# Second self attention of a transformer kernel: projection and attention in one stage, first maxima beside the projection, scores by pairs of heads in 64-row tiles with the maximum as a product of its own

## The diff under test

The two stages become one, `quad_attention(nc, core, name, given, q_dram, k_dram, out)`. The units are taken in an order that finishes the first group's batch and heads after four of them; beside the 12 other units and the 16 value tiles stand 48 of the 81 items (maxima and one transpose) that come ahead of step 0, and 33 follow. GpSimd now takes the low parts, and VectorE takes the high parts and half of the bf16 copies. A group is two tiles of 64 rows with two heads each: a score is now, for a pair of heads in the two row tiles, a product of ones with the maximum's rows and a product of k with q accumulated on it, and ScalarE takes two exponentials of 128x1024 per step. A maximum item is now one product into one of three banks, reduced as 128x512. Loads wait for the stores in the same stage. The bytes loaded are the same, in 16 transfers of 16 rows x 2 heads a group where there were 8 of 16 rows x 4 heads.

```diff
-def quad_attention(nc, core, name, q_dram, k_dram, values, q_narrow, k_narrow, out):
...
+def quad_attention(nc, core, name, given, q_dram, k_dram, out):
...
     SC = HD16 ** -0.5
+    TILES, SIDE = 2, P // 2
     HALVES = S // 512
     PER = HALVES * BT
     GROUPS = B * H16 // QUAD
     STEPS = GROUPS * PER
-    RING, SLOTS_OF_PROBS = 3, 3
-    HL = 4 * HD16
-    PEAKS = BT * HALVES * 2
-    AHEAD = PEAKS + 8
+    BANKS, SLOTS_OF_PROBS = 3, 3
+    PEAKS = BT * HALVES * QUAD
+    AHEAD = PEAKS + 16
     PEAK, TURN, FOLD = "peak", "turn", "fold"
...
+        b, c, y = g // 4, g // 2 % 2, g % 2
+        return b, c, y
+
+    def head_of(g, i, tile):
+        b, c, y = place(g)
+        return b * H16 + GH * c + GH // 2 * tile + 2 * y + i
...
+    units = []
+    for b in range(B):
+        for c in range(DC):
+            for m in range(QB // B):
+                units += [(c, QB // B * b + m), (DC + c, QB // B * b + m)]
+    FIRST_UNITS = 2 * QB // B
+    UNITS = len(units)
...
-        g, s, x, pair = m // PEAKS, m % PEAKS // 4, m % 4 // 2, m % 2
-        work_at[-1 if m < AHEAD else (m - AHEAD) // 2].append((PEAK, g, s, x, pair))
+        g, s, x, i, tile = m // PEAKS, m % PEAKS // 8, m % 8 // 4, m % 4 // 2, m % 2
+        work_at[-1 if m < AHEAD else (m - AHEAD) // 4].append((PEAK, g, s, x, i, tile))
...
-            work_at[PER * (g - 1) + PER - (AHEAD - PEAKS) // 2].append((TURN, g))
+            work_at[PER * (g - 1) + PER - (AHEAD - PEAKS) // 4].append((TURN, g))
         else:
-            work_at[-1].insert(PEAKS + 2, (TURN, 0))
-        work_at[min(PER * (g + 1) + 2, STEPS)].append((FOLD, g))
+            work_at[-1].insert(PEAKS + 4, (TURN, 0))
+    for part in range(GROUPS * HALVES):
+        work_at[min(BT * (part + 1) + 2, STEPS)].append((FOLD, part))
...
+    first = list(work_at[-1])
+    beside = {}
+    for j in range(FIRST_UNITS, UNITS):
+        beside[j], first = first[0:2], first[2:]
+    for t in range(NT):
+        n = 1 + t % 2
+        beside[UNITS + t], first = first[0:n], first[n:]
...
+        q = st.sb("q", [P, 2, TILES, S], F32R)
+        k = st.sb("k", [P, 2, TILES, S], F32R)
+        max_rows = st.sb("max_rows", [P, 2, TILES, S], F32R)
+        ones2 = st.sb("ones2", [P, P], F32R)
+        side, parity = st.sb("side", [P, 2]), st.sb("parity", [P, 2])
...
-        probs = st.sb("probs", [P, SLOTS_OF_PROBS, QUAD, 512])
+        max_parts = st.sb("max_parts", [QUAD * BT, 2, P], F32R)
+        probs = st.sb("probs", [P, SLOTS_OF_PROBS, 2, TILES, 512])
+        flat = probs[:].rearrange("p n i r s -> p (n i r) s")
+        WHOLES = 4
+        whole = flat[:, 0:WHOLES, :]
+        high, low = flat[:, 4:6, :].bitcast(F32R), flat[:, 6:8, :].bitcast(F32R)
         sums = st.sb("sums", [P, HALVES, 512])
-        rsum = st.sb("rsum", [P, BT, QUAD])
-        score_ps = st.ps("score_ps", [P, RING, 512])
+        rsum = st.sb("rsum", [P, 4, 2, 2])
+        score_ps = st.ps("score_ps", [P, 2, TILES, 512])
         sums_ps = st.ps("sums_ps", [P, 512])
-        shared_ps = st.ps("shared_ps", [P, 2, 2, 512])
...
+        shared_ps = st.ps("shared_ps", [P, BANKS, 512])
...
+            for j, (c, m) in enumerate(units):
+                dst = q_dram if c < DC else k_dram
+                b, x = m // (QB // B), (m % (QB // B)) * 512
+                n0 = b * H16 + (c % DC) * GH
+                for part, (src, ready, sent) in enumerate(((high, high_done, high_out), (low, low_done, low_out))):
+                    sp.wait_ge(ready, j + 1)
+                    sp.dma_start(dst[part, n0:n0 + GH, :, x:x + 512].rearrange("h w s -> (h w) s"),
+                                 src[:, j % 2, :].bitcast(F32)).then_inc(sent[j % 2], 16)
+            for u in range(2):
+                sp.wait_ge(high_out[u], 16 * UNITS // 2)
+                sp.wait_ge(low_out[u], 16 * UNITS // 2)
...
-                n = heads_of(g)
                 if g >= 2:
-                    sp.wait_ge(score_done, QUAD * PER * (g - 1))
-                for i, (q_part, k_part) in enumerate(((0, 0), (0, 1), (1, 0), (1, 1))):
+                    sp.wait_ge(score_done, 2 * PER * (g - 1))
+                for n, (q_part, k_part) in enumerate(((0, 0), (0, 1), (1, 0), (1, 1))):
                     for dst, src, part in ((q, q_dram, q_part), (k, k_dram, k_part)):
-                        sp.dma_start(dst[i * HD16:(i + 1) * HD16, u, :, :].bitcast(F32),
-                                     src[part, n[0]:n[-1] + 1:2, :, :].rearrange("h w s -> w h s")
-                                     ).then_inc(loaded[u], 16)
+                        for tile in range(TILES):
+                            row, of = SIDE * tile + n * HD16, head_of(g, 0, tile)
+                            sp.dma_start(dst[row:row + HD16, u, :, :].bitcast(F32),
+                                         src[part, of:of + 2, :, :].rearrange("i w s -> w i s")
+                                         ).then_inc(loaded[u], 16)
...
-                for r in range(2):
-                    sp.dma_start(q[HL + r:HL + r + 1, u, :, :].rearrange("o h s -> o (h s)").bitcast(F32),
-                                 max_rows[:, r, :].bitcast(F32)).then_inc(max_loaded[u], 16)
+                for tile in range(TILES):
+                    for part in range(2):
+                        row = SIDE * tile + part
+                        sp.dma_start(max_rows[row:row + 1, u, :, :].rearrange("o i s -> o (i s)").bitcast(F32),
+                                     max_parts[2 * BT * tile:2 * BT * (tile + 1), part, :].bitcast(F32)
+                                     ).then_inc(max_loaded[u], 16)
...
+            pool.memset(side[:], 0.0).then_inc(masks_done, 1)
+            pool.wait_ge(masks_done, 1)
+            for x in range(4):
+                pool.memset(side[32 * x:32 * (x + 1), x % 2:x % 2 + 1], 1.0).then_inc(masks_done, 1)
+
+            def take_low(j):
+                pool.wait_ge(high_done, j + 1)
+                if j >= 2:
+                    pool.wait_ge(low_out[j % 2], 16 * (j // 2))
+                pool.tensor_tensor(low[:, j % 2, :], whole[:, j % WHOLES, :], high[:, j % 2, :].bitcast(F32),
+                                   ALU.subtract).then_inc(low_done, 1)
+
+            for j in range(UNITS):
+                if j == FIRST_UNITS:
+                    pool.memset(values[:, 0:H16, :, :], 0.0).then_inc(cleared, 1)
+                if j == 2 * FIRST_UNITS:
+                    pool.memset(values[:, H16:2 * H16, :, :], 0.0).then_inc(cleared, 1)
+                take_low(j)
+            pool.wait_ge(cleared, 2)
+            pool.memset(values[:, :, :, HD16:HD16 + 1], 1.0).then_inc(cleared, 1)
+            for t in range(NT):
+                b, c = t // BT, t % BT
+                of = values[:, b * H16:(b + 1) * H16, c, 0:HD16]
+                pool.wait_ge(bank_read, UNITS + t + 1)
+                pool.tensor_tensor(of, of, v_bias[:].rearrange("p (h w) -> p h w", w=HD16), ALU.add).then_inc(v_biased, 1)
...
+                bank = shared_ps[:, used % BANKS, :]
+                if used >= BANKS:
+                    pe.wait_ge(shared_read, used - BANKS + 1)
                 if item[0] == PEAK:
-                    _, g, s, x, pair = item
-                    b, c, odd = place(g)
-                    for i in range(2):
-                        r = 2 * pair + i
-                        rows = slice(32 * r, 32 * (r + 1))
-                        at = b * S + s * P
-                        done = pe.matmul(two[:, i, :], q_narrow[rows, c, at:at + P],
-                                         k_narrow[rows, odd, c, b * S + x * 512:b * S + (x + 1) * 512],
-                                         start=True, stop=True, tile_position=(32 * r, 0))
+                    _, g, s, x, i, tile = item
+                    b, c, y = place(g)
+                    rows = slice(SIDE * tile, SIDE * (tile + 1))
+                    at = b * S + s * P
+                    done = pe.matmul(bank, q_narrow[rows, y, c, at:at + P],
+                                     k_narrow[rows, i, c, b * S + x * 512:b * S + (x + 1) * 512],
+                                     start=True, stop=True, tile_position=(SIDE * tile, 0))
                 elif item[0] == TURN:
                     pe.wait_ge(minus_ready, item[1] + 1)
-                    done = pe.transpose(two[0:QUAD * BT, 0, 0:P], minus_max[:], core.ident[:])
+                    done = pe.transpose(bank[0:QUAD * BT, 0:P], minus_max[:], core.ident[:])
                 else:
-                    pe.wait_ge(sums_copied, HALVES * (item[1] + 1))
-                    for s in range(BT):
-                        done = pe.transpose(two[:, s // 4, s % 4 * P:(s % 4 + 1) * P],
-                                            sums[:, s // 4, s % 4 * P:(s % 4 + 1) * P], core.ident[:])
+                    part = item[1]
+                    pe.wait_ge(sums_copied, part + 1)
+                    for s in range(4):
```

(216 more changed lines are left out.)

174 lines of the change are left out of this document (36 added, 138 removed).

## What the kernel has to compute

```python
def _L1_ffn_ref(x, ln1_g, ln1_b, w_qkv, b_qkv, w_o, b_o, ...):
    D = 256
    H = 16
    DK = D // H
    B, S, _ = x.shape                       # 2, 1024
    h = _layernorm(x, ln1_g, ln1_b)
    qkv = h @ w_qkv + b_qkv
    q, k, v = jnp.split(qkv, 3, axis=-1)
    q = q.reshape(B, S, H, DK)
    k = k.reshape(B, S, H, DK)
    v = v.reshape(B, S, H, DK)
    scores = jnp.einsum('bqhd,bkhd->bhqk', q, k) / np.sqrt(DK)
    attn = jax.nn.softmax(scores, axis=-1)
    o = jnp.einsum('bhqk,bkhd->bqhd', attn, v).reshape(B, S, D)
    x = x + o @ w_o + b_o
    ...
```

## Baseline

| | |
|---|---|
| time, median of 3 runs | 2579.84 us (2577.67 to 2583.59) |
| span of the profiled execution | 2574.2 us |
| PE, DVE, ACT, POOL busy in the span | 84%, 50%, 42%, 25% |
| first projection product of the second self attention | 918.05 us |
| last store of a unit issued / last value tile read | 952.01 us / 963.46 us |
| loads of q and k for groups 0 and 1 issued | 964.96 to 972.32 us |
| first maximum taken / first score product | 965.44 us / 1014.06 us |
| last score product / end of the last output of the stage | 1379.79 us / 1385.32 us |
| landing of a load of k, shortest, median, longest | 6.3, 14.0, 31.5 us |
| PE busy and granted clock, 950 to 1000 us | 30.36 us of 50, 0.67 |
| PE, DVE, ACT busy and granted clock, 1150 to 1200 us | 48.94, 42.76, 36.77 us of 50, 1.00 |

### One profiled run, no edit

One profiled execution on the slowest core, in us unless ns is written; L12 is line 12 of the kernel. 1 busy time (PEld: TensorE's weight loads), 2 busy tenths in 40 slices (PEclk: granted clock), 3 DMA queues, 4 the chain that ended last, 5 costly groups with the idle time before them and its releaser, 6 DMA issues. The chain is left out here.

```text
span 2574.2 us, 36290 instructions
## 1 busy us (share of the span) xinstructions
PE 2169.1 (84%) x12218; PEld 1293.4 (50%) x12219; DVE 1290.8 (50%) x2485; ACT 1078.4 (42%) x2195; POOL 645.0 (25%) x562
## 2 busy tenths in 40 slices
PE   5899999982867976999998599994958999676886
PEld 3333333351853541333334499993348999532554
DVE  5655555246136568888853300004660540355785
ACT  3424444430322631777775244442623444325111
POOL 1228888840421041000000122220002222120111
PEclk9999999995987986999999799997979999878898
DMA  2000000002640045234220766642047566300000
GB/s 67 5 1 9 14 14 14 22 26 81 207 128 1 1 152 66 34 46 56 35 34 26 263 202 202 200 145 88 1 165 265 196 197 201 121 11 1 1 1 33
DMA packets 141678, 214.34 MB, mean 83 GB/s; under 512 B 39648, under 2 KB 97692, under 8 KB 141548
## 3 DMA queue, kind: packets, MB, share of 16 engines
q1 hardware_dynamic: 131276, 186.10, 26.3%
q0 software_dynamic: 9696, 26.49, 2.7%
q10 hardware_dynamic: 576, 0.07, 0.0%
HBM read 182.00 MB, written 30.15 MB: 82 GB/s over the span
## 5 line engine op out<-in xcount | busy, mean ns | idle before, releaser
L2896 PE MATMUL experts_up_ps<-experts_rowT,experts_w 128*128 128x128 f32 x2864 | 340.4, 277 | 0.0
L2896 PEld LDWEIGHTS experts_up_ps<-experts_rowT,experts_w 128*128 128x128 f32 x2864 | 332.3, 194 | 0.2
L1828 ACT ACTIVATE heads_probs<-heads_score_ps 128x512 f32<-128x512 f32 x512 | 267.8, 602 | 141.7 <-PE heads_score_ps L1768 141.7
L1844 DVE TENSOR_REDUCE heads_part_max<-heads_shared_ps 128x2 f32<-128x1024 f32 x256 | 300.1, 1221 | 52.7 <-PE heads_shared_ps L1746 51.8
L3060 DVE TENSOR_TENSOR experts_y<-experts_down_ps,experts_b_now 128x256 f32<-128x256 f32 x78 | 33.1, 425 | 490.3 <-PE experts_down_ps L2906 490.1
L1331 POOL TENSOR_TENSOR core_xT<-core_xT,heads_probs 128x1024 f32<-128x1024 f32 (+1 forms) x112 | 264.1, 2358 | 24.7 <-ACT heads_probs L1504 11.0
L2964 ACT ACTIVATE experts_hT<-experts_up_ps,experts_b_now 128x128 f32<-128x128 f32 x624 | 208.6, 368 | 84.8 <-PE experts_up_ps L2896 66.5
L1543 DVE TENSOR_REDUCE heads_part_max<-heads_shared_ps 128x1 f32<-128x512 f32 x256 | 164.5, 686 | 146.5 <-PE heads_shared_ps L1373 146.3
L2845 POOL DMA_INDIRECT y_dram<-experts_y,experts_index x101 | 102.1, 1011 | 451.1 <-DVE experts_y L3060 407.3
L1504 ACT ACTIVATE heads_probs<-heads_score_ps 128x1024 f32<-128x1024 f32 x128 | 131.2, 1025 | 177.5 <-PE heads_score_ps L1400 176.2
L1768 PE MATMUL heads_score_ps<-heads_q,heads_k 66*128 66x512 f32 x512 | 187.8, 447 | 4.0 <-ACT heads_probs L1828 4.0
(11 more groups left out here) (564 smaller groups left out, 3228.4 us busy)
## 6 DMA issues: line engine op xcount, KB each, us to landing
experts_w<-in_L_ffn_W SPq DMA_DIRECT2D x39, 1024.0 KB, 4.6
experts_w<-in_L_ffn_w SPq DMA_DIRECT2D x39, 1024.0 KB
experts_w<-in_L_ffn_W SPq DMA_DIRECT2D x23, 512.0 KB
experts_w<-y_dram SPq DMA_DIRECT2D x20, 512.0 KB, 6.8
experts_b_now<-in_L_ffn_b SPq DMA_DIRECT2D x78, 128.0 KB
heads_q<-l_queries SPq DMA_DIRECT2D x32, 256.0 KB, 12.2
heads_k<-l_keys SPq DMA_DIRECT2D x32, 256.0 KB, 14.0
l1f_w<-in_L_ffn_W SPq DMA_DIRECT2D x8, 1024.0 KB, 10.7
```

The costliest lines, as they stand in the source:

```text
L1828: act.activation(probs[:, t % SLOTS_OF_PROBS, r, :], score_ps[:, i % RING, :], ACT.Exp, scale=SC).then_inc(exp_done, 1)
L1844: dve.tensor_reduce(part_max[:, g % 2, 2 * pair:2 * pair + 2, s, x], two, AX.X, ALU.max).then_inc(shared_read, 1)
L2896: done = pe.matmul(up_ps[:, f % 4, 0:SLOT], w1_sb[:, u, c, f * P:(f + 1) * P], rowT[:, u % 2, c, :], start=(c == 0), stop=(c == DC - 1))
```

## A guess before measuring

It took idle ScalarE during VectorE's first maxima, then full TensorE with VectorE just behind, as bounds; 16 us front, 10 and 9 us steps make 35, some 3 more from barrier and fold, giving 2542 us, range 2523 to 2563.

## Measured

Run time went up by 0.54%.

The changed kernel took 2588.13 us (median of 15 runs, 2579.95 to 2592.33) where the kernel before, on the same chips, took 2577.67 (median of 15). The ratio on record is 1.0054, with a 95% interval of 1.004 to 1.0069. By it the changed kernel is slower by about 14 us (the two medians differ by 10.5), not faster by 38. The profiled execution has a span of 2590.6 us.

What follows compares the result with a forecast made beforehand.

Steps and rivals of the forecast that it cites:

- the front: Ahead of the first score: early maxima beside the projection bring the first score at about 997 instead of 1014, 16 us saved.
- the steps with maxima: In 108 of the 128 steps: about 2.55 us a step, 0.09 less each, 10 us saved.
- the stage's ends: At the barrier and the shorter last fold: some 3 us more saved.
- the overlap: In steps with maxima: TensorE's 2.45 us and VectorE's 2.4 us, both tight, fit a step of about 2.55 us.
- The way to slower that the prediction named: In 108 steps: each reduce holds a bank, TensorE's queue stalls; step 3.0 us, total about 2594; chance of slower 0.09.
- The steps without maxima: In the 20 steps without maxima: from 2.61 to about 2.15 us by two exponentials of 1.02, 9 us saved.
- the loads end last: In the front: loads of groups 0 and 1 start after the last store, about 959, land about 997, setting the first score.

## Afterwards

### Why the prediction of a faster kernel was wrong

The prediction was 2542 us, from 16 us in the front, 10 us in the steps with maxima, 9 us in those without, and 3 us at the stage's ends. The kernel took 2588.13 us, 14 more than before by the ratio.

**The main cause: a bank that is not free, ahead of other work in TensorE's program.** A bank here is one of the three buffers into which TensorE writes a maximum product and out of which VectorE reduces it. The prediction took TensorE's work of a step (2.45 us) and VectorE's (2.4 us), saw both below the 2.64 us of before, and set the step at 2.55. It was 2.94. Both amounts of work were nearly right (2.49 us each where neither waits); the step that failed is the overlap, that the two would run side by side and the longer one would set the pace. Four maximum products share three banks in the changed kernel, and the third and fourth stand ahead of the second score. The fourth waits until the first of the four has been reduced: product at 1133.19 us, reduce from 1133.61, fourth product at 1134.36. The second score and the values wait with it, and VectorE is then idle 0.47 us until the values are done and the next products come. Each engine waits for the other once in each step. With the third and fourth products moved behind the second score and nothing else changed, the step took 2.49 us and the kernel 2544.35 us, 0.9886 of before (interval 0.9836 to 0.9936). With half of each reduce left out the step took 2.67, shorter by one reduce's saving and not by four; with the product of ones and maximum left out it took 2.71, shorter by one pair of products and not by two. That is what one chain gives: 1.17 us from the step's first maximum product to the fourth, which the first reduce lets go, 0.77 for the fourth and the second score, 1.00 for the values, 2.94 in all. An engine that is full would not give it. Shown in this way are 0.27 of the 0.45 us that the order is worth. The other 0.18 came with the order too, but what of it is wait and what a price of the order itself, with a bf16 product between f32 ones, was not separated. A fourth bank was not tried.

**The way to slower that the prediction named** was of this kind, each reduce holding its bank and TensorE stalled behind it, with a step of 3.0 us and 2594 us in all. That it lies so near 2588 is in part luck: it had 39 us more in the steps with maxima, where 23 were measured, against 25 saved elsewhere, where 15 were. It should have been worked out as the chain of one step, from the position of each product in TensorE's program and the number of banks; the 0.43 us from a product to its reduce and the 0.69 us of one reduce of 512 columns both stood in the profile of before.

**The step of before was sized too small.** 2.64 us is its shortest step. A group of 16 steps took 46.35 us, 2.90 each, since most other steps had 0.2 us more and the copies of the sums, the fold and the turned maxima added 0.6 to 1.4. In the changed kernel 16 steps take 49.74 us. 3.39 us more for each 16 steps makes 23 us over 108 steps, and the 17 us measured from the first to the last score product leave about 6 that the 20 steps without maxima give back. With the products moved, first to last score took 346.9 us, 18.8 less than before and near the 19 that were forecast for all steps. But the terms differ: the plain steps gained more than 0.09 us, and the steps with a copy or a fold lost.

**The steps without maxima** came near the forecast of 2.15: 2.1 to 2.3 us against 2.61, near the two exponentials of 1.02 us that they hold. In all they gave about 7 us and not 9 (20 distances between values add up to 47.0 us, where they were 53.9), as those beside a copy of the sums or a fold took 3.43 and 2.71 us, where they had been 3.25 and 2.99 or 2.61.

**The front** gave 8.4 us and not 16 (the prediction's own figures, 997 against 1014 us, make 17). The prediction let the loads end last, 79 us behind the first projection product, and VectorE's chain before them. The loads' time came out: the transfers filled the DMA engines until 79.6 us behind that product. With reduces of half the length the first score came at 80.3 us and waited 0.18 us for the transfer of the maximum's rows, which waits behind the loads (8.8 us from issue to landing when it was issued 8 us ahead of their end, 1.9 when behind it). What failed is that the loads end last. With whole reduces VectorE's chain ended at 1004.67 us, 83.5 behind the first projection product, and the products that keep TensorE running and the first items of the steps took 4.1 us behind it. The last store of a unit was issued 43 us behind it, where 41 were forecast. The term left out was the value tiles (256 columns of the values each, projected behind the units): with one or two maximum products between them a tile took 1.38 us and not 0.86, of which only 0.31 were the maximum products: the tile's own products went to 1.07. Over 16 tiles that is 8 us. With all first maxima behind the projection the tiles were back at 0.86, but the first score came 20.2 us later.

**The ends of the stage** were to give 3 us and gave none: from the last score product to the next stage 6.9 us passed, where it was 6.1. The changed part as a whole thus grew by 9.4 us, 17.0 in the steps and 0.8 at the end less 8.4 in the front. The rest of the difference lies in code that the change leaves alone.

### What to carry to other kernels

Where two engines hand work round a ring of banks, compare not only their amounts of work but follow one step through the in-order program: which product needs which bank, who frees it and when, and what stands behind it. A product that may wait belongs behind the products that nobody holds up; the order alone was worth 0.45 us of 2.94 in each plain step here. And take a step's price from a whole group of steps, with its copies and folds, not from its shortest one.

### What the runs showed of the hardware

The two row tiles of 64 rows ran together, as they did in the first self attention of the kernel before. In the kernel with two maximum products moved a pair of 64-row products of 512 columns took 0.23 us at a granted clock of 1.00: a pair of bf16 maxima and a pair of products with the maximum's rows together 0.46 us (1202.65 to 1203.11), and each pair of the scores 0.23 (1203.11, 1203.34, 1203.57). Not expected was the price of mixing in the projection: the four f32 products of 128x256 of a value tile took 0.86 us where tiles followed each other, and 1.07 when 64-row bf16 products stood between them and the next four, both at a granted clock of 1.00. Whether the type, the 64 rows or the change of weights costs this was not separated. Cutting the reduce of 1024 columns into two of 512 raised VectorE's time for a step from 2.26 (2 x 1.13, as in the first maxima of the kernel before) to 2.40 us (18 in 10.86 us in the front), and to 2.49 in the steps with the products moved, where 28 ran in 17.41 us without a pause.
